# A gated attention kernel: tile turned and quantised at other places of a step, sums inverted on 128 partitions, another opening

### Which function is being tuned?

```
xn  = layernorm(X)                               # over the 128 features
Q,K,V = xn @ Wq, xn @ Wk, xn @ Wv                # 16 heads of 64
A   = softmax(Q K^T / 8, over keys) V            # full attention, per head
P   = gelu(A) @ Wpost                            # back to 128 features
s   = xn + P
xq  = quantise(xn)     # blocks of 32 features, scale = max|.|/7.5, nearest of a 64-value FP6 grid
wq  = quantise(weight)
g   = silu(xq @ wq.T + bias)
out = X + s * g
```

### What does the change do?

In an odd step the turned tile and its product change places with the second half of the values: the tile is turned at the end of the even step, its product opens the odd step, and the values' second half comes behind it. The eight or nine quantisation operations of VectorE are cut into five parts instead of four. ScalarE's unscaling, centring and gates move to other quarters. The sums are laid out so that 128 partitions with eight sums each are inverted, instead of 32 partitions with 32; a VectorE transpose goes, and the two DRAM transfers and GpSimd's multiplication get other strides. In the opening TensorE gets 18 matmuls that feed nothing (each later overwritten), VectorE quantises the weight at another place, and four first maxima are taken before the second low parts.

```diff
-    sum_d = nc.dram_tensor("sum_scratch", (P // SQ, 2 * HALF // SQ, SQ), F32, kind="Internal").ap()
+    sum_d = nc.dram_tensor("sum_scratch", (2, P // SQ, SQ, HALF // SQ), F32, kind="Internal").ap()
...
                 before.append((("k", n + 1, 0), ("k", n + 1, 1), ("q", n + 1, 1), ("v", n + 1, 0))[r])
-            if r == 3:
+        if half == 0 and r == 3 and n > 0:
+            behind.append(("turn_x", n - 1))
+        if half == 1:
+            if r == 0:
+                before.append(("ffn", n - 1) if n > 0 else ("w",))
+            if r == 0 and n + 1 < NP:
                 behind.append(("v", n + 1, 1))
-        if half == 1:
-            if r == 0 and n > 0:
-                before.append(("turn_x", n - 1))
-                behind.append(("ffn", n - 1))
-            if r == 0 and n == 0:
-                before.append(("w",))
-            if r == 1 and n % HP in (4, 5) and n // HP + 1 < B:
-                before.append(("x", n // HP + 1, n % HP - 4))
             if r == 1:
-                behind.append(("quant", n))
+                before.append(("quant", n))
             if r == 3 and n + 2 < NP:
                 before.append(("q", n + 2, 0))
+            if r == 3 and n % HP in (4, 5) and n // HP + 1 < B:
+                behind.append(("x", n // HP + 1, n % HP - 4))
             if s == NS - 1 and r == 3:
                 before.append(("turn_x", n))
                 behind.append(("ffn", n))
...
-        sums, turned_sums = sb("sums", [P, P]), sb("turned_sums", [P, SQ])
-        group_sums, sums_turned, sums_flat = sums[:, 0:SQ], turned_sums[:, :], turned_sums[0:SQ, :]
+        group_sums, sums = sb("group_sums", [P, 2 * HALF // SQ]), sb("sums", [P, P // SQ, 2 * HALF // P])
+        sums_flat = sb("sums_flat", [P, 2 * HALF // P])
...
+        N_WARM = 18
...
             def store_sums(s):
-                sp.wait_ge(folded, s + 1)
-                above(sp, sums_loaded, 16 * s)
-                sp.dma_start(sum_d.rearrange("g b i -> (g b) i"), sums_turned).then_inc(sums_stored, 16)
+                sp.wait_ge(group_summed, s + 1)
+                above(sp, sums_loaded, 32 * s)
+                sp.dma_start(sum_d.rearrange("h g i b -> (g i) h b"), group_sums[:, :].rearrange("p (h b) -> p h b", h=2)).then_inc(sums_stored, 16)
 
             def load_sums(s):
                 sp.wait_ge(sums_stored, 16 * (s + 1))
-                sp.dma_start(sums[0:SQ, :].rearrange("b (g i) -> b g i", g=P // SQ), sum_d.rearrange("g b i -> b g i")).then_inc(sums_loaded, 16)
+                for h in (0, 1):
+                    sp.dma_start(sums[own[h], :, :], sum_d[h].rearrange("g i b -> g (i b)").rearrange("g (r c) -> r g c", r=DH)).then_inc(sums_loaded, 16)
 
             def store_inverse(s):
                 sp.wait_ge(flat_inverted, s + 1)
                 above(sp, inv_loaded, 32 * s)
-                sp.dma_start(inv_d.rearrange("h (b i) -> (h b) i", i=SQ), sums_flat).then_inc(inv_stored, 16)
+                sp.dma_start(inv_d.rearrange("h (r c) -> (h r) c", r=DH), sums_flat[:, :]).then_inc(inv_stored, 16)
...
-            def project_v(use):
+            def project_v(use, tiles=range(QT)):
                 _, n, half = use
                 at = (n % HP) * P
...
-                for t in range(QT):
+                for t in tiles:
                     for h in (0, 1):
                         tokens = half * HALF + t * P + h * DH
                         last = mm(w[own[h], t * P:(t + 1) * P], xT[n // HP][:, tokens:tokens + DH], w_v[:, at:at + P],
                                   start=True, stop=True, tile_position=col[h])
-                last.then_inc(filled, 1)
+                if tiles[-1] == QT - 1:
+                    last.then_inc(filled, 1)
...
+            pe.wait_ge(consts_set, N_SET)
+            for _ in range(N_WARM):
+                mm(peaks[:, 0, :], ones_r[:, :], max_rows[0][:, :], start=True, stop=True)
             pe.wait_ge(ident_loaded, 16)
             transpose_x(("x", 0, 0))
             project(("q", 0, 0))
             project(("k", 0, 0))
             transpose_x(("x", 0, 1))
             first_peak(0)
+            pe.wait_ge(xT_ready, 2)
+            first_peak(1)
             project(("q", 0, 1))
+            first_peak(2)
             project(("k", 0, 1))
-            for i in range(1, 6):
+            pe.wait_ge(lows_ready, 2)
+            for i in range(3, 7):
                 first_peak(i)
-            pe.wait_ge(lows_ready, 4)
-            project_v(("v", 0, 0))
-            first_peak(6)
-            project_v(("v", 0, 1))
+                project_v(("v", 0, 0), range(i - 3, i - 2))
+            project_v(("v", 0, 1), range(0, 1))
             first_peak(7)
-            pe.wait_ge(consts_set, N_SET)
+            project_v(("v", 0, 1), range(1, QT))
             turn(("turn", 0))
...
-            def centre(p):
-                b, t0, nt = parts[p]
...
+            def centre(b, part):
+                act.wait_ge(means_ready, part_of(b, 0) + 1)
+                for t in range(4 * part, 4 * part + 4):
                     last = sa.activation(x_in[:, t, :], x_in[:, t, :], ACT.Identity, bias=stats[:, 5, b, t:t + 1])
-                last.then_inc(centred, 1)
+                if part == 1:
+                    last.then_inc(centred, 1)
...
+                gates_now = n % HP == 1 and n > 1
                 for r in range(4):
-                    if r == 0 and ahead and half == 1:
-                        copy_v(("v", n + 1, 1))
+                    if r == 0 and half == 1 and n > 0:
+                        copy_square(("turn_x", n - 1), quant_T)
+                    if r == 0 and half == 0 and n % HP in (5, 6) and (n - 1) // HP + 1 < B:
+                        copy_xT_later(("x", (n - 1) // HP + 1, n % HP - 5))
+                    if r == 1 and half == 1:
+                        if ahead:
+                            copy_v(("v", n + 1, 1))
+                        unscale(n)
                     exps(s, 2 * r)
+                    if n + 2 < NP and half == 1 and r == 3 and gates_now:
+                        high(("q", n + 2, 0))
...
-                    if n + 2 < NP and half == 1 and r == 3:
+                    if n + 2 < NP and half == 1 and r == 3 and not gates_now:
                         high(("q", n + 2, 0))
-                    if half == 1 and r == 0 and n > 0:
-                        copy_square(("turn_x", n - 1), quant_T)
                     if s == NS - 1 and r == 3:
                         copy_square(("turn_x", n), quant_T)
...
-                    if half == 1 and r == 1 and n % HP in (4, 5) and later < B:
-                        copy_xT_later(("x", later, n % HP - 4))
                     if by_vector(s, 2 * r):
                         exps(s, 2 * r + 1)
                     if r == 0 and s > 0:
                         copy_acc(s - 1)
-                    if half == 1 and r == 1:
-                        unscale(n)
-                    if half == 0 and r == 3 and n % HP == 1 and n > 1:
+                    if half == 1 and r == 2 and gates_now:
                         gates(n // HP - 1)
                     if later < B:
-                        if half == 0 and r == 3 and n % HP == 2:
+                        if half == 1 and r == 2 and n % HP == 2:
                             negate_means(part_of(later, 0))
-                            centre(part_of(later, 0))
-                        if half == 1 and r == 2 and n % HP == 2:
+                        if half == 1 and r > 1 and n % HP == 2:
+                            centre(later, r - 2)
+                        if half == 0 and r == 0 and n % HP == 3:
                             square(part_of(later, 0))
                         if half == 0 and r == 3 and n % HP == 3:
...
-                gp.tensor_tensor(att[p % HP][:, halves[s % 2]], raw[s % 2][:, :], inv[s % 2][:, :], ALU.mult).then_inc(normalised, 1)
+                by_32 = lambda a: a.rearrange("p (b i) -> p b i", i=SQ)
+                gp.tensor_tensor(by_32(att[p % HP][:, halves[s % 2]]), by_32(raw[s % 2][:, :]),
+                                 inv[s % 2][:, :].rearrange("p (i b) -> p b i", i=SQ), ALU.mult).then_inc(normalised, 1)
...
-                done = [before + (0, 3, 5, 8)[part] + (part > 0 and src is not None)]
+                done = [before + (0, 2, 3, 5, 7)[part] + (part > 0 and src is not None)]
...
+                elif part == 1:
                     step(v.scalar_tensor_tensor(g, h, BIG, q, ALU.mult, ALU.add))
-                elif part == 1:
+                elif part == 2:
                     step(v.scalar_tensor_tensor(f, h, -BIG, g, ALU.mult, ALU.add))
                     step(v.tensor_tensor(q, q, f, ALU.subtract))
-                elif part == 2:
+                elif part == 3:
                     step(v.tensor_tensor(q, q, h, ALU.add))
                     step(v.scalar_tensor_tensor(q, q, 0.0, h, ALU.is_le, ALU.mult))
+                else:
```

(92 more changed lines are left out.)

### Where does the old version spend its time?

The page is one execution under the profiler, slowest core; times in us unless marked ns, Lnnn a source line. Parts: engine busy times, 40 slices in busy tenths (PEclk is TensorE's granted clock), DMA queues, the critical chain, the costliest instruction groups (busy, mean ns, idle before and its releaser), DMA issues.

```text
span 1388.2 us, 25953 instructions
## 1 busy us (share of the span) xinstructions
PE 1351.9 (97%) x9810; PEld 736.2 (53%) x9810; DVE 1129.9 (81%) x1563; ACT 766.7 (55%) x1059; POOL 1152.7 (83%) x548
## 2 busy tenths in 40 slices
PE   5899999999999999999999999999999999999998
PEld 2455555555455555555555454555555455555588
DVE  6688888888888888888888898888888888888633
ACT  2355556555556665555556556555555555555583
POOL 1488899889889889888988899898889889988850
PEclk9999999999999999999999999999999999999999
DMA  2011112111111112211111111121111101122284
GB/s 81 17 41 53 52 58 77 42 61 58 58 48 65 55 42 66 69 51 54 64 56 42 64 56 57 48 64 56 42 64 56 47 28 49 63 66 70 84 272 130
DMA packets 70551, 87.60 MB, mean 63 GB/s; under 512 B 30494, under 2 KB 44574, under 8 KB 70428
## 3 DMA queue, kind: packets, MB, share of 16 engines
q1 hardware_dynamic: 70428, 85.95, 19.3%
HBM read 69.66 MB, written 16.25 MB: 62 GB/s over the span
## 4 chain that ended last, share of the span: by engine, by line
PE 88%; DVE 9%; issue 1%; ACT 1%; DMA 0%; POOL 0%; SPq 0%
PE acc L523 29%; PE scores L504 23%; PE peaks L483 12%; PE extra L406 9%; PE scores L513 5%; DVE half_maxes L942 5%; PE extra L419 4%; PE scores L587 4%; PE extra L447 1%; PE extra L454 1%; DVE extra L909 1%; DVE quant_tmp L908 1%; DVE turned_sums L985 0%; ACT x_in L618 0%; PE extra L429 0%
## 5 line engine op out<-in xcount | busy, mean ns | idle before, releaser
L825 POOL TENSOR_TENSOR prob_sum<-prob_sum,probs 128x1024 f32<-128x1024 f32 x384 | 914.7, 2382 | 89.0 <-ACT probs L702 48.0
L942 DVE TENSOR_REDUCE half_maxes<-peaks 128x2 f32<-128x1024 f32 x504 | 616.4, 1223 | 170.1 <-PE peaks L483 164.6
L702 ACT ACTIVATE probs<-scores 128x1024 f32<-128x1024 f32 x357 | 355.2, 1024 | 489.2 <-PE scores L513 485.9
L523 PE MATMUL acc<-probs,vals 128*64 128x512 f32 x2048 | 486.1, 595 | 0.0
L523 PEld LDWEIGHTS acc<-probs,vals 128*64 128x64 f32 x2048 | 139.0, 137 | 234.7 <-issue 225.2
L483 PE MATMUL peaks<-k_hi,q_hi 64*128 64x512 f32 x1008 | 231.9, 455 | 8.9 <-DVE half_maxes L942 8.8
L825 POOL TENSOR_TENSOR prob_sum<-probs 128x1024 f32<-128x1024 f32 x64 | 153.4, 2397 | 87.1 <-ACT probs L702 87.1
L483 PEld LDWEIGHTS peaks<-k_hi,q_hi 64*128 64x128 f32 x1008 | 95.2, 184 | 213.4 <-issue 142.4
L504 PE MATMUL scores<-q_hi,k_hi 64*128 64x512 f32 x1024 | 203.1, 393 | 0.0
L504 PE MATMUL scores<-q_hi,k_lo 64*128 64x512 f32 x1024 | 202.5, 392 | 0.0
L504 PE MATMUL scores<-q_lo,k_hi 64*128 64x512 f32 x1024 | 202.1, 391 | 0.0
(11 more groups left out here) (155 smaller groups left out, 947.1 us busy)
## 6 DMA issues: line engine op xcount, KB each, us to landing
max_rep<-max_scratch SPq DMA_DIRECT2D x62, 512.0 KB, 4.0
inv_sum<-inv_scratch SPq DMA_DIRECT2D x128, 128.0 KB, 2.8
att_scratch<-att SPq DMA_DIRECT2D x48, 256.0 KB, 2.1
probs<-att_scratch SPq DMA_DIRECT2D x8, 512.0 KB, 5.9
max_scratch<-turned SPq DMA_DIRECT2D x252, 1.0 KB
xTs<-att_scratch SPq DMA_DIRECT2D x4, 512.0 KB, 3.5
out_dram<-xn SPq DMA_DIRECT2D x8, 256.0 KB, 3.2
max_rows<-max_scratch SPq DMA_DIRECT2D x126, 2.0 KB
```

Source lines behind the costliest of these rows:

```text
L523: last = mm(acc[own[h], :], vals[(s // 2) % 2][:, j, own[h]], probs[j][:, h, :], start=(k == 0), stop=(k == KT - 1), tile_position=col[h])
L702: sa.activation(probs[j][:, :, :], src[:, :, :], ACT.Exp, scale=DH ** -0.5).then_inc(probs_ready, 1)
L825: gp.tensor_tensor(prob_sum[s % 2][:, :, :], before[:, :, :], probs[order(s)[j]][:, :, :], ALU.add).then_inc(probs_summed, 1)
L942: v.tensor_reduce(half_maxes[:, :, f // 2, f % 2], peaks[:, :, :], AX.X, ALU.max).then_inc(peaks_read, 1)
```

### How long did it take before?

| | |
|---|---|
| median of three runs | 1389.54 us (1388.74 to 1390.49) |
| time of the profiled execution | 1389.97 us |
| its span | 1388.2 us |
| TensorE (PE) busy | 1351.9 us, 97% |
| VectorE (DVE) busy | 1129.9 us, 81% |
| GpSimd (POOL) busy | 1152.7 us, 83% |
| ScalarE (ACT) busy | 766.7 us, 55% |
| granted TensorE clock | 0.994 |
| chain that ended last | PE 88%, DVE 9%, issue 1%, ACT 1% |

### What did the forecast say?

TensorE was taken to bound the steps, with gains only from its idle time in the opening and a few waits: 1389.5 - 6.5 (opening) - 4.6 (centring) + 2 (new waits) = 1380.4 us; predicted 1380.5 us, range 1375 to 1387 us.

### Did it help?

The edit saved 1.0% of the run time.

The kernel after takes 1375.77 us (median; 1374.99 to 1376.79), against 1389.51 us before: ratio 0.9899, interval 0.9886 to 0.9913, which is 13.7 us less. The profiled executions differ by 15.0 us (1374.99 against 1389.97 us, spans 1373.2 against 1388.2 us).

A forecast was written before the change was run, and what follows sets the result against it.

The forecast's parts named there:

- What VectorE saves in the steps lies off the path: In the steps: TensorE is busy nearly throughout, so VectorE's dropped transpose and shorter inversions give no gain.
- The opening, 6.5 us: Ahead of step 0: earlier reductions 3.1 us, higher clock about 2.6 us, weight quantisation partly moved ahead about 1 us.
- 3.1 us less where 3.1 us were forecast: Opening, VectorE's first maxima to the turn: four reductions, two low parts, four more take some 11.4 us, not 14.5 us.
- The 2.6 us put down to the empty matmuls: Opening: 18 empty matmuls fill TensorE's wait, so two projections and the turned rows run at the higher clock, about 2.6 us.
- Centring, 4.6 us: Turned tiles' wait for the copies of values, 4.6 us in three places, goes since centring leaves that quarter.
- New waits, 2 us: Steps: 2 us allowed for second values awaiting the gate's sum and query projections behind the last quantisation part.
- Slower, if a margin is overrun by 0.45 us in each odd step: Either new wait's margin overrun in about 31 odd steps: 14 us come back, time about 1394 us; slower 0.07.

### Why was the prediction right, and where its sum was wrong?

The forecast was a gain of 9 us to 1380.5 us, within 1375 to 1387 us; the time is 1375.8 us, near the fast edge. The new opening alone gave 5.3 us of the 13.7 us (1384.95 us against 1390.27 us); the steps, 8.2 us shorter, gave the rest. The main cause of the measured outcome lies there and was not in the sum: VectorE's queue in the odd steps is shorter, so that TensorE's peaks there no longer come late. With the quantisation put back into four parts and the sums back to 32 partitions, and everything else as in the kernel after, the kernel took 1391.8 us, as long as before or slightly longer, and its steps lasted 15.4 us more than those of the kernel after. That the time still fell into the range is partly luck: the sum left out a gain in the steps and a loss in the steps, and they cancelled in part.

- **"What VectorE saves in the steps lies off the path": wrong.** This is the step that failed. VectorE was 81% busy over the span, but in quarters 1 and 2 of an odd step it ran almost without a gap for some seven microseconds. A reduction of peaks came 1.27 us after its peak had begun, and the next peak, which overwrites what is reduced, came late by 0.36 us. After, the reduction follows by 0.60 us, and a pair of steps is 0.36 us shorter. The profile showed it before the change: 9% of the chain that ended last lay on VectorE, and the list of TensorE's waits had 24 waits of the peaks for VectorE's maxima, one in each of 24 odd steps. The forecast took no account of either. The list shows too little: of 0.36 us a time only 0.19 us appeared as idle, since the records of TensorE overlap (0.39 us long, 0.23 us from start to start) and a delay is first hidden in that overlap. On this the Trainium skill, Perfetto Trace Analysis, section Tensor Engine Instruction, says that the profiler estimates the end of TensorE's instructions instead of observing it; the trace agrees, the gap between starts shows 0.36 us and the idle column 0.19 us.
- **The two reliefs cover for each other.** With the four parts alone put back the steps lost 5.2 us, with the old sums alone 1.2 us, with both 15.4 us; an undisturbed pair took 39.84, 39.6 and 40.06 us, against 39.64 us with neither. Five parts move two operations to where VectorE waits; the short inversion takes about 0.3 us from the same run of operations. Either one keeps half or more of what the two give an undisturbed pair.
- **The opening, 6.5 us: near in size, its parts not settled.** (Its three terms add up to 6.7 us.) With the new opening alone the kernel took 5.3 us less. The reductions with what stands between them, from the first to the turn, took 12.3 us instead of 14.5 us, 2.2 us less where 3.1 us were forecast. The 2.6 us put down to the empty matmuls (a higher clock in the first projections) came as far as the first reduction, and no farther. In five of six traces with them the first projection took 1.08 us, as forecast, and the first reduction began 3.3 to 3.5 us earlier than without them (at 15.15 to 15.34 us, against 18.64 us); in the trace of the kernel after the clock had fallen again by the projections (1.66 us). In the end nothing of it is to be seen: without the empty matmuls the kernel took 1376.92 us, not told apart from 1375.77 us.
- **Centring, 4.6 us: right in kind, a little large.** The wait of the turned tiles was to go, since centring leaves that quarter. Put back, centring cost 3.4 us, as a wait of 4.0 us in three places. A likely reason, which was not tried, is that the turned tile's new place hides a part of the old wait: its copy is not needed until the next quarter's product.
- **New waits, 2 us: the places were wrong.** The allowance was for two waits that did not cost time. The second values behind the gate's sum, and the query projections behind the last quantisation part, wait only with their weight loads; no wait of their matmuls is shown. What was given back lies at the transposes of a later sequence's rows, six pairs of steps: they are 1.1 to 1.8 us longer than an undisturbed pair, and were 0.6 to 0.7 us longer before, some 5 us in all. Before, the transposes stood in quarter 1 and put 0.88 us between two peaks, of which 0.26 us came back, since the late peak of quarter 2 was then less late. Now that VectorE is on time nothing comes back, and at their new place two peaks lie 1.42 us farther apart, 0.3 us of it a wait for the low part of the queries. This is read from the trace; putting them back alone was not tried.
- **"Slower, if a margin is overrun by 0.45 us in each odd step": did not come,** but its size was of the right kind. It happened with the opposite sign, as 0.36 us that each of 24 odd steps no longer lost.

Roughly, by the runs: the opening 5 us, VectorE's relief 15 us, the other moves in the steps 7 us back, which is 13 us of the 13.7 us measured. The split holds in this order only: the 15 us were taken with the other moves in place, and the relief alone, added to the kernel before, was not run. There the 24 late peaks, 0.36 us each, make some 9 us. The terms are from single traces and different kernels, and they interact, so none is good to better than a microsecond or two.

### What carries over to other kernels?

An engine at 81% can bound one quarter of a step. Look there for the stretch in which its queue has no gap, and for what the bounding engine reads from it next; then move small operations to where that engine waits, before trying to remove any. A wait of a fraction of a microsecond that stands in the list of waits in nearly every turn of the loop can be worth more than its idle sum (here 24 waits of 4.7 us idle, 0.36 us each from start to start), and is best measured from start to start. A short delay can be missing from the matmuls' waits altogether and stand only at the weight loads.

### What was not expected of the hardware?

The sums now travel in smaller pieces, 110489 packets instead of 70551, 70430 of them under 512 B instead of 30494, and the time of the queue's packets rose from 19.3% to 20.6% of the DMA engines' span only. GpSimd's multiplication with strides takes 1535 ns instead of 1281 ns. Neither showed in the time: with the old path the kernel was not faster (1377.62 us).

TensorE's clock in the opening did not stay up behind the empty matmuls in the trace of the kernel after. These are windows of it: stretch, length, TensorE's busy time, granted clock, DMA share, GB/s. Behind the empty matmuls it was idle from 8.07 to 9.87 us and again for 0.8 us. In 12 to 16 us it was granted 0.57 on the mean, mostly the lower of the two levels (1.2 and 2.4 GHz), and in 28 to 32 us the lower one throughout, after a stretch in which it had waited for VectorE's reductions. The granted clock is not to be trusted in the first microseconds: for 12 to 16 us of the kernel before it says 1.00, while the projection there took 1.97 us instead of 1.08 us.

```profile
6.00:12.00 6.00, 3.44 (x28) 1.00 0.63 225
12.00:16.00 4.00, 4.00 (x24) 0.57 0.48 131
...
28.00:32.00 4.00, 3.31 (x20) 0.50 0.00 0
```

The five other traces with the empty matmuls had the higher clock in 12 to 16 us (1.00) and were 1.4 to 1.6 us ahead of this one at the first reduction. But all five then fell to 0.50 to 0.68 in 48 to 52 us, where this trace, and the one without empty matmuls, had 1.00; from the turn to the first mark they took 36.3 to 38.0 us, these two 33.9 and 34.0 us. So the lead was lost again before step 0 was over. Why the clock fell there in some traces and not in others is open.

The first mark of the six kernels with the new opening and the empty matmuls lay between 62.90 and 65.12 us, a spread of 2.2 us, and that of the kernel after is the earliest; a single trace says no more than that about the opening.
